# Graph network in four layers on one core: layer 1 hands on the factor of the next layer norm, and the weighing of messages moves to POOL

### What is the reference?

```python
x = _layernorm(x + L0(x, src, dst, ...))      # sum of sent rows, product, relu, layer norm
x = _layernorm(x + L1(x, W1, attn, src, dst)) # attention over the edges of a receiver
x = _layernorm(x + L2(x, src, dst, ...))      # mean of normalised rows
x = _layernorm(x + L3(x, edge_index, edge_type, ...))  # gated unit (GRU)

def L1(h, W, attn_w, src, dst):
    z = h @ W
    e = leaky_relu((z @ attn_w[:d])[src] + (z @ attn_w[d:])[dst], 0.01)
    alpha = softmax of e over the edges of one receiver
    return segment_sum(alpha[:, None] * z[src], dst)

def L2(h, src, dst, gamma, beta, W_self, W_neigh, b):
    hn = layernorm(h) * gamma + beta
    deg = segment_sum(1, dst)
    h_neigh = segment_sum(hn[src], dst) / maximum(deg, 1)[:, None]
    return hn @ W_self + h_neigh @ W_neigh + b
```

### What was edited?

Layer 1 computes, beside its layer norm, the factor that the next layer norm would have (the product of a root and an inverse of a second variance), stores it in a new column of the table for the messages and keeps it in `lastc` for the rows themselves. AB writes 1.0 in that column. Layer 2 takes no statistics of its input: ScalarE scales its own rows by `lastc`, POOL scales the gathered messages in place in S, in L2 by `rdeg` and in L1 by the attention weights, which are now transposed to a tile of their own (`mx`) before the phase begins. In L1 TensorE adds x through a product with the identity in place of VectorE's addition. The orders of the stages change with it. The table's rows are 131 wide in place of 130.

```diff
-        DF = D + 2
+        DF = D + 3
...
-        ph["L1"] = phase(T // W, "ts wt sc y " + LN2, "ldx ldm lda sto")
+        ph["L1"] = phase(T // W, "wt ts sc y bn2 ag2 arg:2 sqj rcj nmj fd shj apa", "ldx ldm sto")
         ph["G2"] = phase(GS, "", "gat:4")
         ph["C2"] = phase(CS[1], CG, "ldx sto")
-        ph["L2"] = phase(T // W, "bn3 ag3 vq sq3 r3 wq wt ts sc " + LN1 + " u tr ev y " + LN2, "ldx ldm sto")
+        ph["L2"] = phase(T // W, "wt ts sc u tr ev y " + LN2, "ldx ldm sto")
...
-                    if take is not None:
-                        if q.old(g, 2):
-                            sp.wait_ge(*q.done("wt", g - 2))
-                            hold()
-                        sp.dma_start(flat(ring(A_, r % 2)), spread(take, g, W)).then_inc(rg["lda"][r], 16)
-                    if table is not None and take is None:
+                    if table is not None and early:
...
             moved(20)
-            SPQ.told(sp, "rk")
+            send(tkq, seq(take1_d))
...
+            def scale(out_, source, weights):
+
+                return g_.tensor_tensor(out_, source, weights.unsqueeze(2).to_broadcast([P, W, D]), ALU.mult)
+
+            def scale_tile(q, weights):
+                def f(g, r):
+                    rows = tiles(S, g, W)[:, :, 0:D]
+                    scale(rows, rows, tiles(weights, g, W)).then_inc(st["wt"], 1)
+                return f
+
+            q1, q2 = ph["L1"], ph["L2"]
+            pool.wait_ge(*V.at("rdeg"))
+            unrolled(q1.steps, [(0, scale_tile(q1, mx))])
             finish(pool, "L1")
+            hold()
             straight("G2", homei, tab12)
+
+            pool.wait_ge(*V.at("msgs"))
+            unrolled(q2.steps, [(0, scale_tile(q2, rdeg))])
             finish(pool, "L2")
             straight("G3", homei, tab3)
...
-                v.tensor_tensor(OW[:, r, :, D:DF].rearrange("p t k -> p k t"), rsj[:, k, 1:4:2, :],
+                if g == 0:
+                    v.memset(OW[:, :, :, D + 1:D + 2], 1.0)
+                v.tensor_tensor(OW[:, r, :, D:DF:2].rearrange("p t k -> p k t"), rsj[:, k, 1:4:2, :],
                                 sdj[:, k, 4:5, :].to_broadcast([P, 2, W]), ALU.mult).then_inc(st["fd"], 1)
...
+            dve.wait_ge(*PEQ.at("rdeg"))
+            do(v.tensor_copy(mx[:, :], PS[:, 7, 0:T]))
+            step(v.tensor_copy(sS[:, :], PS[:, 6, 0:T]), "rdeg")
             q = ph["L1"]
-            def weigh(g, r):
-                dve.wait_ge(*q.done("ts", g))
-                dve.wait_ge(*q.moved("lda", g, r))
-                if q.old(g, 2):
-                    dve.wait_ge(*q.done("sc", g - 2))
-                v.tensor_tensor(flat(ring(A3_, r % 2)), banks(0), flat(ring(A_, r % 2)), ALU.mult).then_inc(st["wt"], 1)
+
+            def variances(g, r):
+                dve.wait_ge(*q.done("ag2", g))
+                v.tensor_scalar(arg[:, r, 0, :], mv2[:, r, :, 1], EPS, None, ALU.add).then_inc(st["arg"], 1)
+                dve.wait_ge(*q.done("arg", g, 1))
+                v.scalar_tensor_tensor(arg[:, r, 1, :], arg[:, r, 0, :], EPS, mv2[:, r, :, 1], ALU.mult, ALU.add)\
+                    .then_inc(st["arg"], 1)
+
+            def inverses(g, r):
+                dve.wait_ge(*q.done("sqj", g))
+                v.reciprocal(rsj[:, r, 0:2], sdj[:, r, 0:2]).then_inc(st["rcj"], 1)
+
+            def means(g, r):
+                dve.wait_ge(*q.done("rcj", g))
+                v.scalar_tensor_tensor(nm2[:, r, :], mv2[:, r, :, 0], -1.0, rsj[:, r, 0, :], ALU.mult, ALU.mult)\
+                    .then_inc(st["nmj"], 1)
+
+            def next_scale(g, r):
+                dve.wait_ge(*q.done("rcj", g))
+                v.tensor_tensor(tiles(lastc, g, W), sdj[:, r, 0, :], rsj[:, r, 1, :], ALU.mult).then_inc(st["fd"], 1)
+
+            def next_column(g, r):
+                dve.wait_ge(*q.done("rcj", g))
+                if q.old(g):
+                    dve.wait_ge(*q.moved("sto", g - R, r))
+                v.tensor_tensor(OW[:, r, :, D + 1], sdj[:, r, 0, :], rsj[:, r, 1, :], ALU.mult).then_inc(st["shj"], 1)
             unrolled(q.steps, [
-                (0, weigh),
-                (2, rc_stage(q, "rc2", "sq2", sd2, rs2)),
-                (0, scan_stage(q, A2_, ("y", 2), lambda r: flat(ring(A3_, r % 2)), "wt")),
-                (2, nm_stage(q, "nm2", "rc2", mv2, rs2, nm2)),
-                (1, ya_stage(q, ybank(2), lambda r: ring(X_, r), lambda g, r: q.moved("ldx", g, r))),
-                (1, bn_stage(q, "bn2", st2, ybank(2), lambda g, r: q.done("ya", g))),
-                (1, ag_stage(q, "ag2", "bn2", st2, mv2))])
-            dve.wait_ge(*PEQ.at("rdeg"))
-            step(v.tensor_copy(sS[:, :], PS[:, 7, 0:T]), "rdeg")
+                (2, inverses),
+                (2, means),
+                (0, scan_stage(q, A2_, ("y", 2), lambda r: banks(0 if r % 2 == 0 else 6))),
+                (1, bn_stage(q, "bn2", st2, ybank(2), lambda g, r: q.done("y", g))),
+                (1, ag_stage(q, "ag2", "bn2", st2, mv2)),
+                (1, variances),
+                (2, next_column),
+                (2, next_scale)])
 
 
             gated("C2")
             finish(dve, "G2")
-            do(v.tensor_tensor(mx[:, :], S[:, :, D + 1], S[:, :, D + 1], ALU.mult))
-            do(v.tensor_tensor(rdeg[:, :], S[:, :, D + 1], sS[:, :], ALU.mult))
+            step(v.tensor_tensor(rdeg[:, :], S[:, :, D + 1], sS[:, :], ALU.mult), "msgs")
 
 
             q = ph["L2"]
 
-            def message_stats(g, r):
-                if q.old(g, 1):
-                    dve.wait_ge(*q.done("ag3", g - 1))
-                for j in range(W):
-                    one = S[:, DS(g * W + j, 1), 0:D] if not isinstance(g, int) else S[:, g * W + j:g * W + j + 1, 0:D]
-                    ins = v.bn_stats(st3[:, j, :], one.rearrange("p o d -> p (o d)"))
-                ins.then_inc(st["bn3"], 1)
-
-            def message_var(g, r):
-                dve.wait_ge(*q.done("ag3", g))
-                v.tensor_tensor(rs3[:, r, :], mv3[:, r, :, 1], tiles(mx, g, W), ALU.mult).then_inc(st["vq"], 1)
-
-            def message_scale(g, r):
-                dve.wait_ge(*q.done("r3", g))
-                v.tensor_tensor(rs3[:, r, :], rs3[:, r, :], tiles(rdeg, g, W), ALU.mult).then_inc(st["wq"], 1)
             unrolled(q.steps, [
-                (0, message_stats),
-                (1, rc_stage(q, "rc1", "sq1", sd1, rs1)),
-                (4, rc_stage(q, "rc2", "sq2", sd2, rs2)),
-                (1, nm_stage(q, "nm1", "rc1", mv1, rs1, nm1)),
-                (1, rc_stage(q, "r3", "sq3", sd3, rs3)),
-                (4, nm_stage(q, "nm2", "rc2", mv2, rs2, nm2)),
-                (0, ag_stage(q, "ag3", "bn3", st3, mv3)),
-                (0, bn_stage(q, "bn1", st1, lambda r: ring(X_, r), lambda g, r: q.moved("ldx", g, r))),
-                (0, message_var),
-                (1, message_scale),
-                (3, ya_stage(q, ybank(2), lambda r: ring(X_, r))),
-                (2, scan_stage(q, A3_, ("y", 2), lambda r: banks(6))),
-                (3, bn_stage(q, "bn2", st2, ybank(2), lambda g, r: q.done("ya", g))),
-                (0, ag_stage(q, "ag1", "bn1", st1, mv1)),
-                (3, ag_stage(q, "ag2", "bn2", st2, mv2))])
+                (3, rc_stage(q, "rc2", "sq2", sd2, rs2)),
+                (3, nm_stage(q, "nm2", "rc2", mv2, rs2, nm2)),
+                (1, scan_stage(q, A3_, ("y", 2), lambda r: banks(6))),
+                (2, ya_stage(q, ybank(2), lambda r: ring(X_, r))),
+                (2, bn_stage(q, "bn2", st2, ybank(2), lambda g, r: q.done("ya", g))),
+                (2, ag_stage(q, "ag2", "bn2", st2, mv2))])
             gated("C3")
...
+            def turns1(g, r):
+                pe.wait_ge(*q.done("wt", g))
+                if q.old(g, 2):
+                    pe.wait_ge(*q.done("sc", g - 2))
+                turn(wide(0 if r % 2 == 0 else 6), S[:, g * W:(g + 1) * W, 0:D], W).then_inc(st["ts"], 1)
+
             def y1(g, r):
+                pe.wait_ge(*q.moved("ldx", g, r))
                 pe.wait_ge(*q.done("sc", g))
                 if q.old(g, 2):
                     pe.wait_ge(*q.done("apa", g - 2))
-                total(2 + 2 * (r % 2), [(ring(A2_, r % 2), w1s)], None).then_inc(st["y"], 1)
+                for hh in range(2):
+                    a = slice(4 * hh, 4 * hh + 4)
+                    yo = wide(2 + 2 * (r % 2))
+                    mm(yo[:, a, :], ident[:, :], ring(X_, r)[:, a, :], True, False)
+                    for j in range(4 * hh, 4 * hh + 4):
+                        ins = mm(yo[:, j, :], ring(A2_, r % 2)[:, j, :], w1s[:, :], False, j == 4 * hh + 3)
+                ins.then_inc(st["y"], 1)
             pe.wait_ge(*V.at("take"))
-            unrolled(q.steps, [(0, slot_rows(q, 0, freed="wt")), (1, y1)])
-            pe.wait_ge(*SPQ.at("rk"))
-            for h in range(2):
-                ins = te.transpose(PS[:, 7, h * HT:(h + 1) * HT], rkq[0:HT, h, :], ident[0:HT, 0:HT])
```

(77 more changed lines are left out.)

### Where does the old version spend its time?

How to read it: one execution, slowest core, us unless ns; L and a number is a source line. 1 busy time by engine, 2 the same in 40 slices (tenths; PEclk the granted TensorE clock), 3 DMA queues, 4 the chain that set the end, 5 groups by cost and what they waited for, 6 DMA issues and landing times. The chain is left out here.

```text
span 3286.1 us, 50595 instructions
## 1 busy us (share of the span) xinstructions
PE 2544.2 (77%) x10375; PEld 1460.2 (44%) x10375; DVE 2839.1 (86%) x13067; ACT 2512.6 (76%) x6221; POOL 1883.0 (57%) x1727
## 2 busy tenths in 40 slices
PE   2989898988988677688812659885777888699995
PEld 1445454544545444344402554443665444344442
DVE  4999999999998899599987988998997899677775
ACT  2899999999999577788851447888998788545553
POOL 6887787777777577377750007772000777244445
PEclk9998999999998788799955769997887999899997
DMA  3565666554454444355626975555444455333331
GB/s 93 170 194 192 171 161 163 156 156 156 156 157 150 136 142 148 95 156 171 174 56 175 287 241 143 173 173 148 144 152 136 138 171 174 112 96 101 100 100 56
DMA packets 230395, 490.88 MB, mean 149 GB/s; under 512 B 54643, under 2 KB 113139, under 8 KB 230087
## 3 DMA queue, kind: packets, MB, share of 16 engines
q1 hardware_dynamic: 175536, 409.25, 38.8%
q0 software_dynamic: 51200, 77.54, 10.5%
q10 hardware_dynamic: 3350, 0.86, 0.1%
HBM read 277.95 MB, written 211.32 MB: 149 GB/s over the span
## 5 line engine op out<-in xcount | busy, mean ns | idle before, releaser
L580 POOL DMA_INDIRECT S<-t,homei x600 | 631.7, 1053 | 776.6 <-issue 769.0
L1253 PE MATMUL PS<-BUF,whT 128*128 128x512 f32 x1476 | 695.2, 603 | 4.0 <-ACT BUF L1561 4.0
L777 DVE BATCH_NORM_STATS2 st<-BUF 128x6 f32<-128x128 f32 x2952 | 600.2, 275 | 4.0 <-issue 0.4
L1268 PE MATMUL PS<-ident,BUF 128*128 128x128 f32 x2952 | 425.0, 289 | 218.7 <-ACT BUF L1561 80.6
L1268 PEld LDWEIGHTS PS<-ident,BUF 128*128 128x128 f32 x2952 | 347.1, 149 | 387.0 <-issue 218.8
L1253 PE MATMUL PS<-BUF,ident 128*128 128x512 f32 x984 | 518.4, 652 | 0.0
L1672 ACT ACTIVATE BUF<-BUF,nm,rs 128x128 f32<-128x128 f32 x984 | 392.4, 479 | 49.4 <-DVE nm L979 49.1
L1253 PE MATMUL PS<-bias,ones 3*128 3x512 bf16 x492 | 204.2, 415 | 267.5 <-ACT BUF L1561 122.1
L1253 PEld LDWEIGHTS PS<-BUF,whT 128*128 128x128 f32 x1476 | 260.8, 193 | 233.7 <-issue 226.2
L1253 PE MATMUL PS<-wsc,BUF 128*128 128x128 f32 x1968 | 363.2, 323 | 0.0
L594 POOL DMA_INDIRECT out_dram<-BUF,sci x200 | 194.3, 972 | 263.6 <-ACT BUF L1672 140.5
(11 more groups left out here) (225 smaller groups left out, 4797.7 us busy)
## 6 DMA issues: line engine op xcount, KB each, us to landing
t<-BUF SPq DMA_DIRECT2D x147, 520.0 KB
BUF<-t SPq DMA_DIRECT2D x147, 512.0 KB
t<-BUF SPq DMA_DIRECT2D x122, 512.0 KB, 6.4
BUF<-in_x_dram SPq DMA_DIRECT2D x97, 512.0 KB
out_dram<-BUF SPq DMA_DIRECT2D x97, 512.0 KB
BUF<-keep_d SPq DMA_DIRECT2D x50, 512.0 KB, 5.5
BUF<-same_d SPq DMA_DIRECT2D x25, 512.0 KB, 5.9
BUF<-take_d SPq DMA_DIRECT2D x25, 512.0 KB, 4.8
```

What stands on the lines that cost most here:

```text
L580: g_.indirect_dma_start(out=S[:, t, 0:width], out_offset=None, in_=table[:, :], in_offset=bass.IndirectOffsetOnAxis(ap=index[:, t:t + 1], ...
L777: ins = v.bn_stats(stats[:, j, :], src_[:, j, :])
L1253: return te.matmul(o, a, b, start=start, stop=stop)
L1268: ins = te.transpose(o[:, j, :], source[:, j, :], ident[:, :])
```

### How fast was the old version?

| what | value |
|---|---|
| median of 3 runs | 3285.75 us (3281.55 to 3292.08) |
| the profiled execution's own time, its span | 3287.87 us, 3286.1 us |
| busy: PE, DVE, ACT, POOL | 2544.2, 2839.1, 2512.6, 1883.0 us |
| first and last weighing of L1 (L1177, 25 times) | start at 1778.2 and 1950.6 us |
| first and last message statistics of L2 (L1203, 200 times) | start at 2255.5 and 2499.7 us |
| G2 and G3 and the others: L580, 600 gathers | 631.7 us busy, 1053 ns each |
| product of 128x512 with the identity, L1253, 984 records | 518.4 us busy |
| one bn_aggr of 8 (L786) and one root (L1531) in L1 | 0.64 us, 0.30 us |
| the weighing (L1177) in L1, median | 1192 ns |

### What happened to the run time?

The edit cost 3.1% of the run time.

The changed kernel takes 3386.71 us, median of 4 runs (3384.49 to 3397.57), against 3285.74 us before. The ratio is 1.0312, with a 95% interval of 1.0284 to 1.034: slower. The forecast was 3375 us, within 3315 to 3435.

The account below looks back on a forecast made before the run. TensorE was to bound layer 1 and a loop within one step through ScalarE, TensorE and VectorE to bound layer 2: 3285.75 - 20 (layer 1) + 115 (layer 2) = 3381 us; forecast 3375 us, range 3315 to 3435.

Parts of the forecast that it names:

- ScalarE at 7.5 us and VectorE at 6.2 us a step: Layer 2: busy time each engine keeps per step after the change, against 10.2 us a step before.
- The size of the loop: Layer 2: one loop inside a step, from scaling through root to next scaling, takes 14.8 us against 10.2.
- The term that was too small: Layer 2 loop: TensorE's transposes of the scaled rows, taken as 1.09 us from the profile before.
- The product: Layer 2 loop: TensorE's product of rows k-1, 6.2 us at a mixed clock, from 2380.55 to 2386.76 us.
- 25 steps of 4.6 us more, 115 us: Layer 2: the loop lengthens each of 25 steps by 4.6 us, adding 115 us.
- a step of 6.2 us, which saves 25 us: Layer 1: TensorE with four identity records more, at clock 0.74, sets 6.2 us a step; 25 x 1.0 us saved.
- 5 us lost at the start: Layer 1: the first step also waits for the weights to be transposed and for POOL, about 5 us.
- net -20: Layer 1 as a whole: 25 us saved, about 5 us lost at the start, net -20 us.
- The other side: Layer 2: the loop does not bind, ScalarE's 7.5 us set the step, kernel 3198 us; faster given 0.06.
- the forecast put it at 4.3: Layer 2: the product at the fast clock throughout, about 4.3 us; step 12.9 us, layer 2 loses 68 us.

### Why was the prediction right, and where its terms missed?

**The main cause.** The change is slower because its new orders close a loop over three engines within one step of layer 2. ScalarE scales the rows of step k; TensorE transposes them and then makes the product of step k-1, which stands behind in its order; VectorE adds, takes statistics and aggregates; ScalarE takes the root of k-1 and only then may scale the rows of k+1. Over the whole layer the step went from 10.40 to 14.88 us in the mean, while ScalarE's and VectorE's busy time in its middle fell from over 203 of 210 us to 128 and 116 of 280 us, and layer 2 took 103.5 us more, where the whole profiled execution took 96.6 us more. With all the work left as it is, and only the product put ahead of the transposes of the scaled rows on TensorE, the kernel took 3228.62 us in place of 3386.71; with only the scaling moved one step ahead on ScalarE, 3242.94 us.

**The removal of work does pay.** The forecast counted ScalarE at 7.5 us and VectorE at 6.2 us a step of layer 2 by busy time, and said that this is not what sets the step. With TensorE's product ahead of those transposes, the step is 8.45 us, under the 10.40 of before, and the kernel takes 57 us less than before. So the loss lies in the order, not in POOL's new part or in the wider rows.

**The size of the loop.** It was summed by durations of the kernel before: scaling 3.18, transposes 1.09, product 6.2, addition 1.23, statistics 1.66, aggregates 0.64, root 0.3 and 0.5 for handovers, 14.8 us. Measured between the starts of VectorE's additions: steps of about 14.9 and 15.9 us in turn, 15.36 in the mean of the 22 from the second addition to the last but one. The term that was too small is the transposes: they take 1.97 us, as TensorE comes out of an idle of 6.43 us at its slower level. The product was right in the mean and not in any one step: it takes 5.64 and 6.66 us in turn, part of its pairs of records at 0.64 us and part at 0.39 us. That 6.2 us, read from one step of a kernel with other gaps, met this mean is in part luck.

**From the step to the phase.** Forecast were 25 steps of 4.6 us more, 115 us; layer 2 took 103.5 us more. The loop binds only while there are rows left to scale. Over 23 intervals between additions the step was 15.33 us in place of 10.49, 111 us more; the last interval was 4.60 in place of 8.27 us, and the entry into the phase 3.8 us shorter. So the growth of a step was taken a little too small, 4.6 us (14.8 less 10.2) against 4.8, and counted at the ends where it does not apply. C3 and L3 added 2.8 us that nothing here explains.

**Layer 1 was mis-sized.** The forecast had a step of 6.2 us, which saves 25 us, and 5 us lost at the start, net -20; measured was -9.2 us. The steady step is 5.96 us between scans, near the forecast, but not for the reason given. The 6.2 us were TensorE's, at a granted clock of 0.74; TensorE was granted 0.97 and was busy 97.29 of 128 us, and the fullest engine was VectorE, busy 113.78. What was left out is that POOL's 25 products hold up VectorE: during their 46.39 us a VectorE operation of 8 elements with two SBUF inputs takes 1.66 to 1.94 us in place of 0.17, and a step takes 12.97 us. With POOL's product in layer 1 cut to one column the operations took 0.17 us, layer 1 took 21.0 us less and the kernel 3368.17 us, 18.5 us less.

The Trainium skill, "SBUF — State Buffer", section "SBUF: two separate sides", says that VectorE and GpSimd (POOL) share a port pair, and that whichever starts first holds it for its whole instruction while the other fully blocks: a GpSimd operation on one side, on the other a VectorE operation in a two-port mode or, against a GpSimd operation that reads SBUF, one with two SBUF inputs. The traces of layer 1 agree on which operations wait: the small ones with two SBUF inputs do, while the scan, with one input in SBUF and one in PSUM, stays at 2.33 us beside 2.35 us later, and the statistics, which read PSUM alone, at 1.65 us beside 1.66. How long one waits is another matter: about one product of POOL each in layer 1 (1.86 us), but 18.56 us, the ten products left, for one such operation of layer 2 in the kernel with layer 1's product cut down.

**The other side.** The case that the loop does not bind, 3198 us, had a chance of 0.06. It describes what the change could give with another order: the better of the two orders tried, TensorE's product first, came to 3228.62 us, at a step of 8.45 us in layer 2 and not ScalarE's 7.5.

### What carries over to other kernels?

When a change alters the order of stages in a software pipeline over several engines, follow each wait through every engine's own order until it returns to its start, and divide the length of that loop by the steps that it spans: the step is the largest of these and of the engines' busy times. Moving one stage by one place can turn a loop over two steps into a loop over one, and taking away work that is not on the loop does not help against it; a root that waits for the last result should stand behind everything that feeds the next one, and a product should not stand behind transposes that it doesn't need. In the profile such a loop shows as engines that are all half busy, with as many equal waits from engine to engine as there are steps.

### What did the hardware show that was not expected?

- In layer 1 each small two-input VectorE operation beside POOL's back-to-back products took about as long as one product: 1.81, 1.94, 1.93 and 1.66 us in a row, at 1.86 us a product. One with a single input, from SBUF to SBUF, took up to 0.91 us in place of 0.17. A handful of such operations doubled the step, 12.97 against 5.96 us, though they are under 1 us of work.
- One product is not the most that such an operation waits. In layer 2, beside an equal block of 25 products, it took 0.23 and 4.01 us in the changed kernel and 18.56 us in the one with layer 1's product cut down; the two long ones ended with POOL's block, at 2291.65 against 2291.63 us and at 2267.38 against 2267.37. What decides between these was not tested. Work moved to POOL is not free if it runs as one block beside VectorE's small operations.
- TensorE's granted clock followed the gaps: 0.73 in layer 2 with idles of over 6 us before each burst, 0.90 in the same phase with TensorE's product put ahead of the transposes, where TensorE was busy 135.18 of 160 us. In layer 1 it rose from 0.74 (busy 87.87 of 142 us) to 0.97 (97.29 of 128 us). So a loop through TensorE costs more than the sum at the fast level. With ScalarE's scaling moved one step ahead there are steps wholly at that level, with 0.97 us from the start of the transposes to the product and 4.67 us for the product (the forecast put it at 4.3), where the changed kernel has 1.90 and, in the mean, 6.15 us. By these an estimated 12.95 us a step, against 15.36 measured.
